# Scattering the first layer's expert outputs into four zeroed regions that are summed on chip

## The edit

The first stage also writes zeros into four regions of DRAM, each as large as the residual rows. Expert e scatters into region e % 4: experts 0 to 3 write (`bypass`), experts 4 to 7 add, each after the expert four before it has landed. SyncE loads each of the first three regions into a ring of six buffers once it is complete, in eight batches each, and VectorE adds them to `resid` (24 pieces); `resid` is read back from the residual rows once, at the start of the stage. The last region is added in the second layer, batch by batch, ahead of the statistics.

```diff
+REGIONS = 4
+def load_last_region(sp, T, last_region, n):
+    if n >= 2:
+        sp.wait_ge(T.region_added, n - 1)
+    sp.dma_start(T.addend[n % 2][:], in_batch(last_region, n)).then_inc(T.addend_loaded[n % 2], 16)
...
# first stage
+            def fill_regions(b):
+                row = sp.snap(SEQ * b)
+                for region in regions:
+                    sp.dma_start(region[bass.ds(row, SEQ), :].rearrange("(p i) d -> p (i d)", i=TILES), nothing[:])\
+                        .then_inc(regions_filled, 16)
...
                         load_x(sp, src)
+                    fill_regions(b + 1)
...
+            pool.memset(nothing[:], 0.0).then_inc(nothing_made, 1)
...
# first layer's experts
+    ADDENDS = 6
+    FULL_AFTER = EXPERTS - REGIONS
+    ADD_AFTER = 8
...
-            for e in range(EXPERTS):
+            def load_weights(e):
                 parity = e % 2
                 wait(sp, y_read, PER_EXPERT * (e - 1))
...
-            for r in range(RING):
-                sp.wait_ge(scattered[r], 64 * (GROUPS // RING))
-            load_residual(sp, T, h2_rows, 0, T.h3_loaded[0])
+            def wait_landed(e):
+                for G in range(PER_EXPERT * e, PER_EXPERT * (e + 1)):
+                    sp.wait_ge(scattered[G % RING], 64 * (G // RING + 1))
+
+            for e in range(2):
+                load_weights(e)
+            for n in range(BATCH):
+                sp.dma_start(T.resid[:, n * TILES:(n + 1) * TILES, :], in_batch(h2_rows, n)).then_inc(resid_loaded, 16)
+            for e in range(EXPERTS - 1):
+                if e + 2 < EXPERTS:
+                    load_weights(e + 2)
+                if e >= FULL_AFTER:
+                    wait_landed(e)
+                    for n in range(BATCH):
+                        piece = BATCH * (e - FULL_AFTER) + n
+                        wait(sp, added, piece - ADDENDS + 1)
+                        sp.dma_start(addend[piece % ADDENDS][:], in_batch(regions[e - FULL_AFTER], n))\
+                            .then_inc(addend_loaded[piece % ADDENDS], 16)
+            wait_landed(EXPERTS - 1)
+            load_last_region(sp, T, regions[REGIONS - 1], 0)
...
-                if G and G % PER_EXPERT == 0:
-                    for last in range(G - PER_EXPERT, G):
-                        pool.wait_ge(scattered[last % RING], 64 * (last // RING + 1))
+                e = G // PER_EXPERT
+                if e >= REGIONS and G % PER_EXPERT == 0:
+                    for first in range(G - PER_EXPERT * REGIONS, G - PER_EXPERT * (REGIONS - 1)):
+                        pool.wait_ge(scattered[first % RING], 64 * (first // RING + 1))
                 pool.wait_ge(y_scaled, G + 1)
                 for i in range(GROUP):
                     pool.indirect_dma_start(
-                        out=h2_rows[:, :], out_offset=bass.IndirectOffsetOnAxis(ap=ids_out[:, G % RING, i:i + 1], axis=0),
-                        in_=ys[:, G % RING, i, :], in_offset=None, compute_op=ALU.add).then_inc(scattered[G % RING], 16)
+                        out=regions[e % REGIONS][:, :], out_offset=bass.IndirectOffsetOnAxis(ap=ids_out[:, G % RING, i:i + 1], axis=0),
+                        in_=ys[:, G % RING, i, :], in_offset=None,
+                        compute_op=ALU.add if e >= REGIONS else ALU.bypass).then_inc(scattered[G % RING], 16)
...
+            def add(piece):
+                n = piece % BATCH
+                batch = T.resid[:, n * TILES:(n + 1) * TILES, :]
+                if piece == 0:
+                    dve.wait_ge(resid_loaded, 16 * BATCH)
+                wait(dve, added, piece - BATCH + 1)
+                dve.wait_ge(addend_loaded[piece % ADDENDS], 16 * (piece // ADDENDS + 1))
+                dve.tensor_tensor(batch, batch, addend[piece % ADDENDS][:], ALU.add).then_inc(added, 1)
...
                 if G >= LOOK_AHEAD:
                     scale(G - LOOK_AHEAD)
+                half = G - ADD_AFTER - PER_EXPERT * FULL_AFTER
+                if half >= 0:
+                    for piece in range(BATCH // 2 * half, BATCH // 2 * (half + 1)):
+                        add(piece)
+            for piece in range(BATCH // 2 * (GROUPS + LOOK_AHEAD - ADD_AFTER - PER_EXPERT * FULL_AFTER), BATCH * (REGIONS - 1)):
+                add(piece)
...
# second layer
-        for n in range(2, BATCH):
-            load_residual(sp, T, h3_rows, n, h3_loaded[2])
+        for n in range(2, 4):
+            load_last_region(sp, T, last_region, n)
...
+            if b + 3 < BATCH:
+                load_last_region(sp, T, last_region, b + 3)
...
         def prepare_stats(b):
+            batch = T.resid[:, TILES * b:TILES * (b + 1), :]
+            dve.wait_ge(T.addend_loaded[b % 2], 16 * (b // 2 + 1))
+            dve.tensor_tensor(batch, batch, T.addend[b % 2][:], ALU.add).then_inc(T.region_added, 1)
+            dve.drain()
```

More of the change, by code:

```diff
@@ L83, in constants, with in_batch @@
     T.expert_of, T.row_of = row("expert_of", MAX_TILES, I32), row("row_of", MAX_TILES, I32)
-    T.h3_loaded = [ctx.enter_context(nc.semaphore(f"h3_loaded_{n}")) for n in range(3)]
-    return T
-def load_residual(sp, T, rows, n, semaphore):
-    sp.dma_start(T.resid[:, n * TILES:(n + 1) * TILES, :],
-                 rows[n * SEQ:(n + 1) * SEQ, :].rearrange("(p i) d -> p i d", i=TILES)).then_inc(semaphore, 16)
+    T.addend = [ctx.enter_context(nc.sbuf_tensor(f"addend_{n}", [TILE, TILES, D], F32)) for n in range(2)]
+    T.addend_loaded = [ctx.enter_context(nc.semaphore(f"addend_loaded_{n}")) for n in range(2)]
+    T.region_added = ctx.enter_context(nc.semaphore("last_region_added"))
+    return T
+def in_batch(rows, n):
+    return rows[n * SEQ:(n + 1) * SEQ, :].rearrange("(p i) d -> p i d", i=TILES)
+def load_last_region(sp, T, last_region, n):
+    if n >= 2:
+        sp.wait_ge(T.region_added, n - 1)
+    sp.dma_start(T.addend[n % 2][:], in_batch(last_region, n)).then_inc(T.addend_loaded[n % 2], 16)
 def late_weights(nc, ctx, T):
@@ L158, in conv_and_causal_attention @@
 def conv_and_causal_attention(nc, T, x, conv_w, conv_b, wq, bq, wk, bk, wv, bv, gamma, beta, wr,
-                              h2_rows, x2_rows, logits_rows, a1, f1):
+                              h2_rows, x2_rows, logits_rows, regions, a1, f1):
     with ExitStack() as ctx:
@@ L217, in conv_and_causal_attention @@
         rs3 = sb("rs3", [TILE, TILES])
+        nothing = sb("nothing", [TILE, TILES * D])
         ps = ctx.enter_context(nc.psum_tensor("ps", [128, 8, 512], F32))
@@ L251, in conv_and_causal_attention @@
         x2_ready = sem("x2_ready")
+        nothing_made, regions_filled = sem("nothing_made"), sem("regions_filled")
         h2_stored, x2_stored, logits_stored = sem("h2_stored"), sem("x2_stored"), sem("logits_stored")
@@ L303, in step @@
                                  T.resid[:, bass.ds(tile, TILES), :]).then_inc(h2_stored, 16)
+            sp.wait_ge(nothing_made, 1)
             step(-1, True, False, False)
@@ L316, in _ @@
             sp.wait_ge(logits_stored, 16 * BATCH)
+            sp.wait_ge(regions_filled, 16 * REGIONS * BATCH)
         @block.tensor
@@ L898, in _, with experts_by_token_choice @@
             dve.drain()
-def experts_by_token_choice(nc, T, x2_rows, h2_rows, w1, b1, w2, b2):
+def experts_by_token_choice(nc, T, x2_rows, h2_rows, regions, w1, b1, w2, b2):
     GROUP = 4
@@ L932, in experts_by_token_choice @@
         ys = sb("c_ys", [128, RING, GROUP, D])
+        addend = [sb(f"c_addend_{n}", [TILE, TILES, D]) for n in range(ADDENDS)]
         ps = ctx.enter_context(nc.psum_tensor("c_ps", [128, 8, 512], F32))
@@ L947, in experts_by_token_choice @@
         y_done, y_read, y_scaled = sem("c_y_done"), sem("c_y_read"), sem("c_y_scaled")
+        resid_loaded = sem("c_resid_loaded")
+        addend_loaded = [sem(f"c_addend_loaded_{n}") for n in range(ADDENDS)]
+        added = sem("c_added")
         block = ctx.enter_context(nc.Block())
@@ L1103, in _ @@
                     scale(G - LOOK_AHEAD)
+                half = G - ADD_AFTER - PER_EXPERT * FULL_AFTER
[4 more added lines that the diff above has]
+                add(piece)
+            dve.wait_ge(added, BATCH * (REGIONS - 1))
 def tile_table(dve, T, table_ready):
@@ L1141, in tile_table, with sigmoid_attention @@
     dve.drain()
-def sigmoid_attention(nc, ctx, T, ps, h3_rows, split_q, split_k, moe_rows):
+def sigmoid_attention(nc, ctx, T, ps, last_region, split_q, split_k, moe_rows):
     def sb(name, shape, dt=F32):
@@ L1209, in sigmoid_attention @@
     ps_ao = [ps[:, 4 + m, 0:HALF] for m in range(2)]
-    h3_loaded = T.h3_loaded
     high_ready, middle_ready = sem("d_high_ready"), sem("d_middle_ready")
@@ L1288, in sync @@
     def sync(sp):
-        load_residual(sp, T, h3_rows, 1, h3_loaded[1])
+        load_last_region(sp, T, last_region, 1)
         sp.dma_start(moe_rows[EXPERTS * REGION:EXPERTS * REGION + 128, :], T.blank[:]).then_inc(blanks_stored, 16)
@@ L1546, in step @@
                 close_rsqrt(b - 1, 0)
-            if b == 2:
```

(18 more changed lines are left out.)

## What the kernel has to compute

```python
h = conv(x)                                              # 9 taps, 64 -> 128
h = h + attention_0(layernorm(h))                        # causal, then a normalization
x2 = layernorm(h).reshape(6000, 128)
probs = softmax(x2 @ Wr, axis=0)                         # over the tokens
vals, idx = top_k(probs.T, 1024)                         # each of 8 experts picks 1024 tokens
out_e = gelu(x2[idx] @ W1[e] + b1[e]) @ W2[e] + b2[e]
h = h + zeros(6000, 128).at[idx].add(vals * out_e)       # a token may be picked by several experts
h = h + attention_1(layernorm(h))                        # sigmoid weights, 8 heads
h = h + one_expert_per_token(layernorm(h))               # top 1 of 8 experts
```

## The kernel as it stood

| | |
|---|---|
| median of 3 runs (lowest, highest) | 1063.57 us (1061.91, 1064.26) |
| the profiled execution, its own time | 1063.5 us |
| span of the profile | 1061.7 us |
| busy PE / DVE / ACT / POOL | 76% / 52% / 50% / 43% of the span |
| moved by DMA | 78.79 MB, mean 74 GB/s |
| an expert's weight load of 256 KB, issue to landing | 3.1 us |
| PE waiting for gathered rows, 330 to 580 us | 25.9 us, 9 times |
| VectorE waiting for GpSimd's constants at the start of the second layer | 23.4 us, once |

### Profiler output for the unedited kernel

How to read it: one execution, slowest core, us unless ns; L and a number is a source line. 1 busy time by engine, 2 the same in 40 slices (tenths; PEclk the granted TensorE clock), 3 DMA queues, 4 the chain that set the end, 5 groups by cost and what they waited for, 6 DMA issues and landing times. The chain is left out here.

```text
span 1061.7 us, 29057 instructions
## 1 busy us (share of the span) xinstructions
PE 811.9 (76%) x10485; PEld 613.4 (58%) x10486; DVE 551.9 (52%) x2134; ACT 534.9 (50%) x1002; POOL 456.0 (43%) x454
## 2 busy tenths in 40 slices
PE   3888888887211689676753599999999998279996
PEld 3777776665000356454531366677677674179996
DVE  1377666676388554333113246656566652545563
ACT  1444445553100133222212499999999997146663
POOL 2021122221200578888872222764674554524443
PEclk9899999998555599989875699999999999679999
DMA  2151111101120334433332654454354361223331
GB/s 55 44 180 45 45 30 44 42 16 39 46 7 0 85 58 78 75 67 66 42 33 53 167 147 102 92 141 122 88 140 106 83 142 32 66 80 93 90 93 35
DMA packets 73164, 78.79 MB, mean 74 GB/s; under 512 B 19611, under 2 KB 61467, under 8 KB 73059
## 3 DMA queue, kind: packets, MB, share of 16 engines
q1 hardware_dynamic: 52675, 57.50, 20.9%
q0 software_dynamic: 19136, 17.96, 9.3%
q10 hardware_dynamic: 1248, 1.87, 0.7%
HBM read 46.89 MB, written 30.83 MB: 73 GB/s over the span
## 5 line engine op out<-in xcount | busy, mean ns | idle before, releaser
L1469 ACT ACTIVATE d_weights<-d_ps 125x750 f32<-125x750 f32 x384 | 284.8, 794 | 38.3 <-PE d_ps L1312 28.4
L1312 PE MATMUL d_ps<-d_qs,d_ks 96*32 96x375 bf16 (+1 forms) x3072 | 197.9, 329 | 13.2 <-DMA d_qs<-split_q 12.5
L1404 PE MATMUL d_ps<-d_weights,d_v_wide 125*32 125x188 f32 (+2 forms) x2944 | 192.6, 332 | 0.0
L541 POOL TENSOR_TENSOR rs<-ve,minus_half 125x6 f32<-125x6 f32 x24 | 32.5, 1354 | 201.2 <-DVE ve L591 201.2
L1404 PEld LDWEIGHTS d_ps<-d_weights,d_v_wide 125*32 125x32 f32 x2944 | 95.7, 111 | 31.1 <-issue 0.7
L985 POOL DMA_INDIRECT residual_rows<-c_ys,c_ids_out x64 | 101.9, 1592 | 24.8 <-issue 20.4
L1312 PEld LDWEIGHTS d_ps<-d_qs,d_ks 96*32 96x32 bf16 (+1 forms) x3072 | 77.2, 97 | 58.2 <-issue 20.2
L1538 POOL DMA_INDIRECT moe_rows<-d_rows,d_place x48 | 59.1, 1232 | 116.3 <-DVE d_place L1699 87.2
L974 POOL DMA_INDIRECT c_xs<-x_rows,c_ids x64 | 63.8, 997 | 80.5 <-DVE c_ids L1082 65.2
L1060 ACT ACTIVATE c_hT<-c_ps,c_b 128x512 f32<-128x512 f32 x64 | 44.0, 687 | 98.2 <-PE c_ps L1023 97.9
L1898 POOL DMA_INDIRECT out<-e_out,e_token x54 | 52.4, 970 | 76.8 <-DVE e_out L2001 75.9
(11 more groups left out here) (265 smaller groups left out, 1552.5 us busy)
## 6 DMA issues: line engine op xcount, KB each, us to landing
e_rows<-moe_rows SPq DMA_DIRECT2D x54, 128.5 KB, 2.1
split_k<-d_parts SPq DMA_DIRECT2D x8, 562.5 KB
d_ks<-split_k SPq DMA_DIRECT2D x16, 281.2 KB
d_qs<-split_q SPq DMA_DIRECT2D x15, 281.2 KB
c_w<-L_ffn_W SPq DMA_DIRECT2D x16, 256.0 KB, 3.1
split_q<-d_parts SPq DMA_DIRECT2D x7, 562.5 KB, 3.5
xpad<-x SPq DMA_DIRECT2D x16, 187.5 KB, 3.1
x_rows<-x SPq DMA_DIRECT2D x8, 375.0 KB
```

What stands on the lines that cost most here:

```text
L1312: mm = pe.matmul(out[c:end], lhsT[:, c:end], rhs, tile_position=(0, c), **flags)
L1404: mm = pe.matmul(ps_ao[half][32 * j:32 * j + 32, columns], v_wide[:, i, GROUP_HEADS * g + j, :], weights[:, s % WEIGHT_RING, j, columns], ...
L1469: act.activation(weights[:, s % WEIGHT_RING, 2 * u:2 * u + 2, :], ps_scores[u], ACT.Sigmoid, scale=HEAD_D ** -0.5)\
```

## Expected

GpSimd's 20 us saving makes TensorE the limit, but late weights and remaining additions end the stage at 562 to 572 us against 564.4 before; the second layer adds 1 to 3 us. Forecast 1066.5 us, range 1058 to 1076.

## Timing with the edit

Slower: a run takes 1.8% more time than it did.

The changed kernel took 1081.8 us (median of 4 runs, 1077.94 to 1084.06) against 1062.74 us before: a ratio of 1.018, with a 95% interval of 1.0146 to 1.0214. The prediction had 1066.5 us with a range up to 1076: the side was right, the size was not. The profiled execution took 1080.07 us, with a span of 1078.3 us.

The account below looks back on a forecast made before the run.

Parts of the forecast that it names:

- GpSimd sets the pace, and the scatters without addition save about 20 us of it: First layer's expert stage: issuing gathers and scatters bounds it; 32 scatters at 0.97 instead of 1.59 us save about 20 us.
- TensorE then becomes the limit, and but for the late weights the last result is scaled near 535 us: Expert stage after the saving: TensorE at 10.5 to 11 us a group, 15 groups after the first, ending near 535 us.
- The zero fills lie under the first stage and cost nothing: First stage: the 12.3 MB of zero writes lie where the queues are nearly idle.
- Expert 7's weights stand behind two region loads, which stand behind two additions, and TensorE waits about 9 us: SyncE's order, region loads 6 and 7: TensorE's group 14 waits about 9 us, putting the last scaled result near 545 us.
- Sixteen additions of 1.0 us remain and ten of their loads wait for buffers, and that ends at 562 to 572 us: Stage's tail on VectorE: 16 of 24 additions follow the last scaled result, ten 375 KB loads wait, ending at 562 to 572 us.
- The stage's old end lies at 564.4 us: Expert stage before the change: last scatter at 559.5 us plus 1.6 and 3.3 us; the new end comes no earlier.
- The second layer pays 1 to 3 us for its own addition: Second layer: its own addition ahead of the first two batches' statistics costs another 1 to 3 us.

## Afterwards

### Why the prediction was wrong

The main cause of the slowdown is the rate of the region loads. Each 375 KB load spans 125 partitions and ran with the time of about five of the 16 DMA engines (busy share 0.32, 125 GB/s), one every 3.07 us; twelve of them stood behind the last scaled result (the last expert output that VectorE multiplies by its weights), and VectorE waited 27.1 us for them. Loading the same bytes as 112 and 13 partitions, with nothing else changed, took the kernel from 1081.8 to 1052.4 us, 0.8% faster than before the change; splitting them by columns left it at 1082.8 us.

- GpSimd sets the pace, and the scatters without addition save about 20 us of it: right. They took 1.0 us against 1.6 us, 18.7 us less for the 32, and the last scatter started 12.7 us earlier than before, even with a wait of 7.5 us for a late result.
- TensorE then becomes the limit, and but for the late weights the last result is scaled near 535 us: the time is about right, the limit only in part. With the weights of expert 7 moved ahead the last result was scaled at 531.9 us, and TensorE still waited 8.0 us for rows that GpSimd gathers.
- The zero fills lie under the first stage and cost nothing: right. The first scatter started at 375.1 us, against 375.0 before.
- Expert 7's weights stand behind two region loads, which stand behind two additions, and TensorE waits about 9 us: right in place, too small in size. TensorE stood for 14.7 us: the two weight loads of 256 KB took 6.3 us to land rather than the 3.1 us of before, and the last load of the set, of 64 KB, 9.0 us. The first eight products after it took 5.87 us, 0.73 us each against a mean of 0.63. With the weights moved ahead alone the kernel took 1071.04 us, so this wait cost some 11 us. The last result was nevertheless scaled at 539.8 us, ahead of the forecast 545.
- Sixteen additions of 1.0 us remain and ten of their loads wait for buffers, and that ends at 562 to 572 us: this is the step that failed. The addition was sized well (0.96 us) and the mechanism was the right one, but the loads were given no duration of their own. From a last result at 545 us the range leaves 17 to 27 us for all of it, where the tail took 42 us (539.8 to 581.8). So the stage's last addition ended 10 to 20 us later than forecast, and the forecast of 1066.5 us fell short by 15.
- The stage's old end lies at 564.4 us, to which that range was compared: misread. The landing of 3.3 us is counted from the start of the issue, so the 1.6 us of issuing were added twice; SyncE's load behind the last landing was issued at 562.92 us. And the second layer began at 567.97 us, 5.1 us after that load, while in the changed kernel it began 0.5 us after the last addition. Like compared with like, the forecast of 562 to 572 us stood against about 567.5 (an estimate, 567.97 less 0.5). So the side was less sure than it read, and it came out right through the long tail.
- The second layer pays 1 to 3 us for its own addition: not shown. From the start of the second layer to the end of the span the changed kernel took 2.3 us more than before (496.0 against 493.7 us), but the four edits of it, with the same addition, took 493.1 to 495.7 us.

The shape of 125 partitions was the warning ahead of the change. The Trainium skill, on the page "DMA: Bandwidth & Descriptors", section "Why a DMA increments its semaphore by 16 and not by 1", says that a transfer is spread over the largest number of engines up to 16 that divides the slowest dimension of both sides. By that rule, as an estimate, 125 partitions get five engines, 112 get sixteen and 13 get thirteen. This case's traces agree, with a busy share of 0.32 for the loads of 125 partitions and 0.95, scatters included, for the loads split into 112 and 13.

The two faults are not additive: splitting the loads gave 29.4 us, moving the weights 10.8 us, both 34.3 us. The late weights also lie behind two region loads, and TensorE's stand fell from 14.7 to 12.0 us with the loads split alone. With both, the additions no longer ended the stage: they were done at 548.9 us, and the second layer began at 551.96, after the landing of the last scatter.

### What to carry to other kernels

When a change turns a read-modify-write into copies that are loaded and summed on chip, price the loads by a measured rate for their very shape, and ask how many fall after the last result; here the saving of 18 us on GpSimd was real and the tail of 42 us undid it. Check how many DMA engines a transfer's partitions let it use: here a busy share of 0.32 with nothing else running was the sign, and a split into 112 and 13 partitions was the cure. Loads that wait for a consumer's progress must not stand in an issuing queue ahead of loads that the producer needs: that order alone cost TensorE 14.7 us.

### What the runs showed of the hardware that was not expected

- A load of 125 partitions moved 125 GB/s with the DMA engines at 0.32 of their time; twice as many loads, each of half the columns, did no better (119 GB/s at 0.33). Split into 112 and 13 partitions the same pieces came every 1.45 us instead of 3.07 us.
- An indirect scatter that adds took GpSimd 1.62 us to issue where one that only writes took 1.00 us, and it also landed later: the median from issue to landing was 3.3 us for all scatters of the kernel before, which add, and 2.3 us for the 27 writing ones up to 440 us in the kernel after. The landing is counted from the start of the issue, so some 0.6 us of this is the longer issue.
- A wait named "issue" (nothing that the profile shows) of 14.7 us on TensorE was a wait for a weight load: it went away when only that load was moved.
